# A transformer block in float32: value pieces of 512 queries done as two halves of 256

**Trace summary.** One profiled execution on the slowest core, in us unless ns is written; L12 is line 12 of the kernel. 1 busy time (PEld: TensorE's weight loads), 2 busy tenths in 40 slices (PEclk: granted clock), 3 DMA queues, 4 the chain that ended last, 5 costly groups with the idle time before them and its releaser, 6 DMA issues.

```text
span 652.0 us, 13043 instructions
## 1 busy us (share of the span) xinstructions
PE 597.5 (92%) x4436; PEld 305.2 (47%) x4436; DVE 506.0 (78%) x768; ACT 383.3 (59%) x469; POOL 159.7 (24%) x340
## 2 busy tenths in 40 slices
PE   1976889999999999999999999699988799999997
PEld 0543434444444444444444534244433366666665
DVE  7857978888888888888888888588862287777774
ACT  1441056777777767777677677467768645444441
POOL 8250012222221322222222222121314211111110
PEclk9996569999999999999999999899999999999999
DMA  8399400330312303213033031200051013111001
GB/s 205 129 314 250 86 1 7 73 72 13 76 36 44 78 5 74 60 22 76 13 66 75 8 74 43 48 5 10 14 167 43 10 31 103 45 45 46 14 16 33
DMA packets 32514, 41.28 MB, mean 63 GB/s; under 512 B 6352, under 2 KB 21584, under 8 KB 32400
## 3 DMA queue, kind: packets, MB, share of 16 engines
q1 hardware_dynamic: 32464, 40.59, 25.1%
HBM read 25.10 MB, written 15.47 MB: 62 GB/s over the span
## 4 chain that ended last, share of the span: by engine, by line
PE 76%; DVE 11%; ACT 4%; issue 3%; DMA 3%; SPq 1%; POOL 1%; POOLq 0%; DVEq 0%; ACTq 0%
PE ps L788 30%; PE ps L827 22%; DVE max_parts L1092 7%; PE ps L971 5%; PE ps L973 5%; PE ps L983 5%; PE ps L811 4%; ACT probs_long L696 3%; DMA k_parts<-qk_split 2%; DVE xn L1044 1%; PE ps L866 1%; PE ps L965 1%; PE ps L882 1%; DVE qk_split L1051 1%; DMA x_all<-L_attn_X 1%
## 5 line engine op out<-in xcount | busy, mean ns | idle before, releaser
L1092 DVE TENSOR_REDUCE max_parts<-ps 128x2 f32<-128x1024 f32 (+4 forms) x320 | 350.7, 1116 | 61.7 <-PE ps L788 47.7
L696 ACT ACTIVATE probs_long<-ps 128x1024 f32<-128x1024 f32 (+2 forms) x288 | 269.1, 953 | 142.4 <-PE ps L788 140.7
L788 PE MATMUL ps<-k_ext,q_ext 62*128 62x128 f32 (+3 forms) x1152 | 154.2, 341 | 13.0 <-ACT probs_long L696 4.9
L788 PE MATMUL ps<-q_ext,k_ext 64*128 64x512 f32 (+3 forms) x768 | 149.7, 416 | 11.9 <-DVE max_parts L1092 7.9
L601 POOL TENSOR_SCALAR_AFFINE_SELECT probs_long<-probs_long 128x256 f32<-128x256 f32 x192 | 77.0, 409 | 324.1 <-ACT probs_long L696 324.0
L827 PE MATMUL ps<-probs_long,v_ext 128*32 128x512 f32 (+3 forms) x1280 | 149.0, 538 | 0.4 <-POOL probs_long L601 0.4
L788 PEld LDWEIGHTS ps<-k_ext,q_ext 62*128 62x128 f32 x1152 | 100.1, 199 | 75.6 <-ACT probs_long L696 29.5
L788 PEld LDWEIGHTS ps<-q_ext,k_ext 64*128 64x128 f32 x768 | 67.7, 187 | 138.5 <-DVE max_parts L1092 79.3
L722 ACT ACTIVATE silu<-ps 128x512 f32<-128x512 f32 x40 | 23.9, 597 | 52.8 <-PE ps L973 52.8
L983 PEld LDWEIGHTS ps<-down_w,act 128*128 128x128 f32 x320 | 40.4, 192 | 8.5 <-issue 7.7
L983 PE MATMUL ps<-down_w,act 128*128 128x128 f32 x320 | 42.7, 276 | 0.1
(11 more groups left out here) (92 smaller groups left out, 390.0 us busy)
## 6 DMA issues: line engine op xcount, KB each, us to landing
q_ext<-q_parts SPq DMA_DIRECT2D x64, 128.0 KB, 3.5
k_ext<-k_parts SPq DMA_DIRECT2D x64, 128.0 KB, 3.8
q_parts<-qk_split SPq DMA_DIRECT2D x8, 512.0 KB, 2.8
k_parts<-qk_split SPq DMA_DIRECT2D x8, 512.0 KB, 3.8
x_all<-L_attn_X SPq DMA_DIRECT2D x8, 256.0 KB, 4.6
o_dram<-o_sb SPq DMA_DIRECT2D x64, 32.0 KB
o_in<-o_dram SPq DMA_DIRECT2D x8, 256.0 KB, 3.1
linv_in<-linv_dram SPq DMA_DIRECT2D x8, 256.0 KB, 3.5
```

Of the source, the lines that this page charges most:

```text
L696: nc.scalar.activation(heads.rearrange("p (s r) n -> p r s n", r=PAIR), slot_banks(slot, len(pairs) * (hi - lo)) .rearrange("p r (s n) -> ...
L788: mm = nc.tensor.matmul(ps[:, to:to + hi - lo], left_of[rows, g, s, left_at * P:(left_at + 1) * P], right_of[rows, g, s, lo:hi], start=sta ...
L1092: return nc.vector.tensor_reduce(to, scores, axis=AX.X, op=ALU.max)
```

**Timings so far.**

| what | before |
|---|---|
| median of 3 runs | 653.2 us (652.83 to 653.45) |
| profiled execution, its own time | 653.7 us |
| its span in the trace | 652.0 us |
| TensorE (PE) busy | 597.5 us, 92% |
| VectorE (DVE) busy | 506.0 us, 78% |
| ScalarE (ACT) busy | 383.3 us, 59% |
| GpSimd (POOL) busy | 159.7 us, 24% |
| value pieces (L827) on TensorE | 149.0 us, 1280 matmul records |
| scores (L788) on TensorE | 154.2 us for E forms and 149.7 us for M forms as grouped |
| TensorE's idle time ahead of L788 | 13.0 us and 11.9 us |

**Task.**

```
x = X + attention(layernorm(X))      # 16 heads of 8, causal softmax, output projection
x = x + ffn(layernorm(x))            # shared SwiGLU of 128, and 8 experts of 64, the best 2 by softmax
scores = q @ k.T / sqrt(8); masked above the diagonal
attn   = softmax(scores); o = attn @ v
```

**Change tried.** Each value piece of a whole bank (512 queries) becomes two pieces of 256 queries. The first half stands where the piece stood. The second half stands behind the next unit of the order that isn't a value piece, or ahead of the next value piece if that comes first. Pieces of 128, 256 or 384 queries stay whole. The count `pv_done` rises with the last half of a key tile, and only the first half of key tile 0 clears the bank.

```diff
+        def parts_of(k, i):
+
+            lo, hi = spans(k)[i]
+            return [(lo, lo + BANK // 2), (lo + BANK // 2, hi)] if hi - lo == BANK else [(lo, hi)]
+
+        def in_halves(order):
+
+            found, later_half = [], None
+            for what in order:
+                if what[0] == "value":
+                    if later_half is not None:
+                        found.append(later_half)
+                    found.append(("value", (*what[1], 0), what[2]))
+                    later_half = ("value", (*what[1], 1), what[2]) if len(parts_of(*what[1])) == 2 else None
+                else:
+                    found.append(what)
+                    if later_half is not None:
+                        found.append(later_half)
+                    later_half = None
+            return found
+
-        ORDER = order_of(ORDER_TEXT)
+        ORDER = in_halves(order_of(ORDER_TEXT))
...
-            def value_piece(n, g, k, i):
+            def value_piece(n, g, k, i, half):
 
-                lo, hi = spans(k)[i]
+                lo, hi = parts_of(k, i)[half]
...
                 for h in range(HG):
                     mm = nc.tensor.matmul(ps[h * HW:(h + 1) * HW, lo:hi], v_ext[:, g % 2, k, h, :],
-                                          probs(k, h, lo, hi), start=k == 0,
+                                          probs(k, h, lo, hi), start=k == 0 and half == 0,
                                           stop=k == (LOWER if lo < BANK else ST) - 1, skip_group_check=True)
-                if i == len(spans(k)) - 1:
+                if i == len(spans(k)) - 1 and half == len(parts_of(k, i)) - 1:
                     mm.then_inc(pv_done, 1)
```

**Effect.** The kernel now needs 5.8% more time.

The kernel after takes 690.77 us (median of 4 runs, 689.64 to 692.52) against 653.33 us before (652.83 to 653.46): ratio 1.0577, 95% interval 1.0554 to 1.0601. It is 37 us slower, 23 us above the forecast and outside its range.

The account below looks back on a forecast made before the run. The prediction took TensorE to bound the kernel: 96 extra visits at 0.2 us add 19 us, of which 15 us are left after about half of 8 us idle time is filled, giving 668 us, range 661 to 677.

Parts of the forecast that it names:

- TensorE bounds the groups: In a group of four heads, 25.95 us long, TensorE is busy 25.42 us, VectorE 22.27 and ScalarE 18.86.
- Two halves of 256 take 1.14 us and a whole piece 1.00: Value pieces on TensorE, start to start: 0.57 us per 256-column piece, so a cut 512-column piece takes 0.14 us more.
- An extra visit costs 0.2 us: Each of 96 extra visits to value pieces: 0.14 us plus 0 to 0.1 on either side, 19 us in all.
- Half of the 8 us of idle time is filled: TensorE idles 0.5 us in each of 16 groups; earlier scores fill perhaps half, leaving 15 us of added time.
- ScalarE's 7 us to spare in a group absorb later work: ScalarE work waiting for one value piece's end starts a unit of scores later; ScalarE has 7 us spare per group.
- The other side: All 8 us of TensorE's group idle vanish, 96 visits cost 7 us: about 652 us; faster by over 0.2% had chance 0.04.

Follow-up runs that it names:

- E19: Not a run: a unit of scores on TensorE (`q_ext,k_ext 64*128`), whose PSUM slot ScalarE must first clear with an exponential of 1.02 us.
- E6: Not a run: a unit of scores on TensorE, of the kind marked `q_ext,k_ext 64*128` in a timeline.

**Why the prediction was wrong.**

The kernel became 5.8% slower because TensorE, which sets the time of each group, turns from scores to values and back six times more in a group, and each extra turn costs about a third of a microsecond; waits for PSUM slots, uncovered by the shorter pieces, add 0.5 us of a group on balance. The forecast of 668 us (range 661 to 677) had the direction and the first of these causes, with too small a size, and it missed the second.

- **TensorE bounds the groups.** Right. It was idle for 0.54 us of a group of 26.40 us before; VectorE and ScalarE had the same busy time before and after, 22.7 and 19.3 us of a group, and only TensorE's grew, by 2.06 us.

- **Two halves of 256 take 1.14 us and a whole piece 1.00.** Right, as far as the halves stand apart. With the halves cut but left side by side the kernel took 653.8 us against 653.0, and two halves took 1.00 us together. Cutting is free within the noise; the 0.14 us is the fixed price of a visit to the value pieces.

- **An extra visit costs 0.2 us.** This is the step that failed: 0.14 for the halves and 0 to 0.1 us on either side, of which not even the middle was taken. Start to start, the six pieces cost 0.31 to 0.35 us each without waits, 0.33 on average; with two of the six left whole, the other four cost 0.35 each. The missing part lies in the units of scores, and both sides take the upper end. In the kernel before, a unit of 512 columns whose slot is free takes 304.45 - 304.21 = 0.24 us between two other units and 304.77 - 304.45 = 0.32 with a value piece next:

```profile
304.21 0.40 PE L788 MATMUL ps<-k_ext,q_ext 62*128 62x512 f32 x2
304.45 0.39 PE L788 MATMUL ps<-q_ext,k_ext 64*128 64x512 f32 x2
304.77 1.06 PE L827 MATMUL ps<-probs_long,v_ext 128*32 128x512 f32 x8
```

Alone between two value pieces it takes 0.43 us. So each side on which a value piece stands costs about 0.1, and an extra turn, with one such side before the second half and one behind it, 0.14 + 0.10 + 0.10 = 0.34. The row for this stood in front of the prediction: a unit at 317.15 us that took 0.43 us, alone between V3.0 and V3.1, the very position in which the change puts a unit six times a group. The prediction read it as an occasional excess of up to 0.1 us. 96 turns at 0.33 are 32 us, against the 19 that were summed.

- **Half of the 8 us of idle time is filled.** Wrong in sign. In one place a wait of 0.22 us did vanish, but new ones of 0.10, 0.22 and 0.38 us came, 0.48 us of a group on balance. A whole value piece of 1.00 us had covered the time in which VectorE or ScalarE clears the slot that the next unit needs; a half covers 0.57. With the two pieces of the larger waits (V2.1 and V4.0) left whole the kernel took 671.8 us: they carry about half of the loss, 1.2 of 2.47 us in a group.

- **ScalarE's 7 us to spare in a group absorb later work.** True of ScalarE's throughput, and beside the point: what TensorE waits for behind the first half of V4.0 is the end of one exponential, 0.06 us before the next unit (E19) began, however idle ScalarE was elsewhere.

- **The other side: all idle time vanishes and a visit costs 0.07 us, 652 us.** It failed in both parts, as TensorE's idle time grew, from 0.54 to 0.95 us of a group, and a visit cost 0.33 us.

Repeating waits that are passed was no measurable part of the cost: with the second half's waits left out the kernel took 689.8 us.

The weight loads on TensorE show the turn. In the kernel after (`PEld` is the load):

```profile
353.07 0.19 PEld L809 LDWEIGHTS ps<-k_ext,q_ext 62*128 62x128 f32 x2 [0.41 <-issue]
353.18 0.19 PEld L809 LDWEIGHTS ps<-q_ext,k_ext 64*128 64x128 f32 x2
353.74 0.16 PEld L848 LDWEIGHTS ps<-probs_long,v_ext 128*32 128x32 f32 x8 [0.37 <-ACT probs_long L717]
354.31 0.19 PEld L809 LDWEIGHTS ps<-k_ext,q_ext 62*128 62x128 f32 x2 [0.41 <-issue]
```

The unit M5 at 353.07 us follows a half of V0.0, and its load starts when the half gives way, at the very start of the unit. E6 behind it is a unit of scores too, and its load starts 0.11 us later, 0.23 ahead of its first matmul at 353.41. The loads of the half of V0.1 start at 353.74, with its matmuls, and so do those of M6 at 354.31. No load crosses from scores to values or back: in none of the 350 such changes that the trace has between 112 and 400 us does a load start more than 2 ns ahead of its first matmul.

The Trainium skill, page "TensorEngine Tiling (Array Packing)", section "Tiling Modes", says that changing the tiling mode, and not merely the tile, drains TensorE. Scores here use tiles of 64 rows by 128 columns and values 128 by 32, so each turn is such a change, and the trace agrees with it: no load crosses, and a turn and back cost 0.33 us without waits for slots. No run here separates the drain from the loads that can't start early.

Shown by the runs: the cut is free and passed waits are free, both within the noise, the loss comes with the interleaving, and two of the six pieces carry half of it. Shown by the distances in the trace: the division into 1.99 us of turns and 0.48 us of waits. Only argued: that it is the change of tiles which keeps the loads from starting early. A change of operands alone doesn't, as M5 and E6 have swapped operands and the load of E6 goes ahead. But the values behind the transpose of the maxima (V3.0), both with tiles of 128 by 32, load no earlier either (366.89 us for load and matmul), so tiles need not be the whole of it.

**What to carry to other kernels.**

Count the turns between kinds of matmul on TensorE, and price a turn at the place where the profile shows one unit alone between two of the other kind; here that was 0.33 us, 0.14 for the visit and 0.1 on either side of it, and a piece that is cut but stays together cost nothing measurable. Where an in-order engine comes back to a buffer, a long piece of other work ahead of it is also what hides the wait, so splitting it uncovers the latency of the engine that clears the buffer. And a turn taken out is worth its price only where no buffer holds up the next unit: in the one place where it was tried, joining two value pieces saved 0.16 us of a group at once, lost it to waits for VectorE within 2 us, and the kernel took 654.8 us against 653.0.

**What the runs showed of the hardware.**

A matmul of 512 float32 columns cut into two of 256, with the weights loaded again for each, took no longer side by side: 1.00 us for four heads either way, though the records and loads doubled. The fixed 0.14 us of a value piece is thus not a price of the instruction but of entering and leaving its kind of work. A unit of scores of 512 columns whose slot was free took 0.24, 0.32 or 0.43 us with value pieces on none, one or both of its sides.
